# First feed-forward layer of the second token tiles: seven block products for eight in six of eight weight slabs

## The edit

In the second tile (`ti` = 1) six of the eight first-layer slabs, `n` = 2 and 3 of `p` = 0 and all four of `p` = 1, are done as seven block products, each of four matmuls for each of two row pairs: 56 matmuls for 64. DVE makes four sums of the token blocks once a stage (`token_sums`), four sums of each slab (`weight_sum`), and six joins a slab (`join`); ACT copies six partial results a slab out of PSUM (`copy`). The sum slabs take places in the same turn of three buffers. The norms that follow a second tile are made earlier: for attention at the start of `p` = 0 (ACT squares, POOL sums) with the variance in its second layer, and for the next sequence in the second layer of `p` = 0, with squares summed by PE and tokens by DVE; POOL no longer does this in `p` = 1. The order of the first two slabs in `p` = 0 becomes two slabs for one token half, then two for the other.

```diff
 def quads(st, seq, ti, p):
 
-    if ti == 1 and p == 0:
-        return [(n, nh) for nh in range(2) for n in range(3)] + [(3, 0), (3, 1)]
+    if ti == 1:
+        return [(n, nh) for nh in range(2) for n in range(2)] if p == 0 else []
     if fresh(st, seq, ti) and p == 0:
...
 FEED = [(seq, st, idx) for seq in range(BPC) for st in ("f1", "f2") for idx in range(16)]
-RAW_POS = (0, 1, 2, 0, 1, 0, 2, 1)
-SUM_POS = {4: 2, 5: 1, 6: 0, 7: 2}
+SEVEN = {(0, 0): (), (0, 1): (), (1, 0): (2, 3), (1, 1): (0, 1, 2, 3)}
+PLACES = [("raw" if k == 0 else "sum", ti, p, n) for ti in range(2) for p in range(2) for n in range(8)
+          for k in range(2 if n >= 4 or n in SEVEN[ti, p] else 1)]
+PLACE_NO = {key: c for c, key in enumerate(PLACES)}
+assert len(PLACES) % 3 == 0
...
 
+L1_PRODUCTS = ((0, "M1"), (1, "M1"), (0, "M5"), (0, "M6"), (1, "M6"), (1, "M5"), (0, "M2"), (0, "M7"), (1, "M7"), (1, "M2"),
+               (0, "M4"), (1, "M4"), (0, "M3"), (1, "M3"))
+L1_FACTORS = {"M1": ("raw", 0, 0, "B", 0, 0), "M2": ("raw", 4, 0, "B", 4, 0), "M3": ("sum", 3, 0, "B", 4, 1),
+              "M4": ("raw", 4, 1, "T", 3, 0), "M5": ("sum", 1, 0, "T", 0, 0), "M6": ("sum", 0, 0, "T", 1, 0),
+              "M7": ("sum", 2, 0, "T", 2, 0)}
+L1_BANK = {"M1": (0, 3), "M6": (0, 3), "M7": (0, 3), "M4": (0, 3), "M2": (1, 4), "M5": (2, 7), "M3": (2, 7)}
+
...
                         even_row((seq, st, 8 * p + n), half)
                 norms = next_norms(st, seq, ti)
-                if p == 0 or norms is None:
+                if norms is None:
                     return
                 a, b = norms
-                if slot == 17:
+                if ti == 1 and p == 0 and a[0] == "at":
+                    for n, half in ((a, 0), (b, 1)):
+                        if slot == 34 + 7 * half:
+                            ln_squares_sum(*n, half)
+                            ln_mean(*n)
+                if ti == 1 and p == 0 and a[0] == "f1":
+                    if 36 <= slot < 44:
+                        ln_square(*a, slot - 36)
+                    if 50 <= slot < 58:
+                        ln_square(*b, slot - 50)
+                    if slot in (45, 53):
+                        ln_mean(*norms[slot == 53])
+                if p == 0:
+                    return
+                if ti == 0 and slot == 17:
                     ln_squares_sum(*a, 0)
                     ln_mean(*a)
-                if slot == 29:
+                if ti == 0 and slot == 29:
                     ln_squares_sum(*b, 1)
                     ln_mean(*b)
                 if a[0] == "f1" and a[2] == 0:
...
+            def seven(st, seq, ti, p, n):
+
+                f, t0 = (st, seq), ti * NT
+                wt, sums = wb[place("raw", st, seq, ti, p, n)], place("sum", st, seq, ti, p, n)
+                for pr, m in L1_PRODUCTS:
+                    kind, u, r, other, v, nh = L1_FACTORS[m]
+                    b = L1_BANK[m][pr]
+                    bank_free(b)
+                    if kind == "raw":
+                        weights(st, seq, ti, p, n, 0)
+                    else:
+                        pe.wait_ge(g["ssum"].sem, g["ssum"].at((f, ti, p, n, SUMS[u])))
+                    if other == "T":
+                        pe.wait_ge(g["xsum"].sem, g["xsum"].at((f, "T" + str(v + 1))))
+                    else:
+                        normed(pe, st, seq, t0 + nh * 512, CC - 1)
+                    for c in range(4):
+                        if kind == "raw":
+                            c0 = (u + c) * 512 + (2 * pr + r) * 128
+                            w = wt[:, c0:c0 + 128]
+                        else:
+                            c0 = c * 256 + pr * 128
+                            w = quarter(sums, u)[:, c0:c0 + 128]
+                        i = pe.matmul(ps[b][:, :], w, xt(v, c) if other == "T" else xsl(st, v + c, t0 + nh * 512),
+                                      start=(m in ("M1", "M2", "M5") and c == 0), stop=(c == 3),
+                                      skip_group_check=(m not in ("M1", "M2", "M5")))
+                    i.then_inc(g["l_mm"].sem, g["l_mm"].up((f, ti, p, n, pr, m)))
+                    row = 2 * pr
+                    freed[b] = {"M1": ("copy", (f, ti, p, n, pr, "M1")), "M6": ("copy", (f, ti, p, n, pr, "M6")),
+                                "M7": ("copy", (f, ti, p, n, pr, "M7")), "M4": ("gelu", (f, ti, p, n, 0, row + 1)),
+                                "M2": ("gelu", (f, ti, p, n, 0, row)), "M5": ("join", (f, ti, p, n, pr, "M5")),
+                                "M3": ("gelu", (f, ti, p, n, 1, row))}[m]
+
...
+                        for n in SEVEN[ti, p]:
+                            seven(st, seq, ti, p, n)
                         for j in range(4):
                             n = 4 + j
...
+            def seven(f, ti, p, n, before):
+
+                def copy(pr, m):
+                    k = {"M1": 0, "M6": 2, "M7": 4}[m] + pr
+                    no = EV_NO[f, ti, p, 0, 0] + k
+                    if n == SEVEN[ti, p][0]:
+                        act.wait_ge(g["rap"].sem, g["rap"].at(EV_KEYS[no - NE]))
+                    else:
+                        act.wait_ge(g["join"].sem, g["join"].at((f, ti, p, n - 1, pr, {"M1": "M2", "M6": "M3", "M7": "M5"}[m])))
+                    act.wait_ge(g["l_mm"].sem, g["l_mm"].at((f, ti, p, n, pr, m)))
+                    act.copy(evt[no % NE][:, :], ps[L1_BANK[m][pr]][:, :]).then_inc(
+                        g["copy"].sem, g["copy"].up((f, ti, p, n, pr, m)))
+
+                def gelu(n, pr, m):
+                    nh, r = {"M2": (0, 0), "M4": (0, 1), "M3": (1, 0), "M5": (1, 1)}[m]
+                    i = 2 * pr + r
+                    hc = 8 * n + 4 * p + i
+                    if nh == 1 and pr == 0 and n >= 2:
+                        act.wait_ge(g["tsum"].sem, g["tsum"].at((f, ti, p, n - 2, "T4")))
+                    if m == "M4":
+                        act.wait_ge(g["l_mm"].sem, g["l_mm"].at((f, ti, p, n, pr, m)))
+                    else:
+                        act.wait_ge(g["join"].sem, g["join"].at((f, ti, p, n, pr, m)))
+                    src = evt[(EV_NO[f, ti, p, 0, 0] + 4 + pr) % NE] if m == "M5" else ps[L1_BANK[m][pr]]
+                    act.activation(h_place(n, nh, i), src[:, :], AF.Gelu, bias=b1c[:, hc:hc + 1]).then_inc(
+                        g["gelu"].sem, g["gelu"].up((f, ti, p, n, nh, i)))
+
+                if before is not None:
+                    gelu(before, 0, "M3")
+                copy(0, "M1")
+                if before is not None:
+                    gelu(before, 1, "M3")
+                copy(1, "M1")
+                copy(0, "M6")
+                copy(1, "M6")
+                copy(0, "M7")
+                copy(1, "M7")
+                gelu(n, 0, "M2")
+                gelu(n, 0, "M4")
+                gelu(n, 0, "M5")
+                gelu(n, 1, "M4")
+                gelu(n, 1, "M5")
+                gelu(n, 1, "M2")
+                if n == 3:
+                    gelu(n, 0, "M3")
+                    gelu(n, 1, "M3")
...
+                if norms is None:
                     return
                 a, b = norms
+                if ti == 1 and p == 0 and a[0] == "at":
+                    if slot < 8:
+                        square_ahead((st, seq), ti, *a, slot)
+                    elif slot < 16:
+                        square_ahead((st, seq), ti, *b, slot - 8, a)
+                    for n, half in ((a, 0), (b, 1)):
+                        if slot == 36 + 7 * half:
+                            ln_musq(*n)
+                        if slot == 41 + 7 * half:
+                            ln_rstd(*n)
+                if ti == 1 and p == 0 and a[0] == "f1":
+                    if 34 <= slot < 42:
+                        ln_square(*a, slot - 34)
+                    if 48 <= slot < 56:
+                        ln_square(*b, slot - 48)
+                    if slot == 46:
+                        ln_musq(*a)
+                    if slot == 52:
+                        ln_rstd(*a)
+                    if slot == 54:
+                        ln_musq(*b)
+                if ti == 1 and p == 1 and a[0] == "f1" and slot == 47:
+                    tokens("f1", a[1])
+                if p == 0 or ti == 1:
+                    return
                 if 2 <= slot < 10:
...
-                            "S4": (quarter(raw, 1), quarter(sums, 0), ALU.subtract)}[what]
+                    if old[3] >= 4 or old[3] in SEVEN[old[1:3]]:
+                        dve.wait_ge(g["ssum"].sem, g["ssum"].at((f,) + old[1:] + ("S4",)))
+                sig, key = out_of_place(f, old, u)
+                dve.wait_ge(g[sig].sem, g[sig].at(key))
+                if n >= 4:
+                    a11, a12, a21, a22 = (quarter(raw, i) for i in range(4))
+                    out, s1, s2 = quarter(sums, u), quarter(sums, 1), quarter(sums, 0)
+                else:
```

(115 more changed lines are left out.)

82 lines of the change are left out of this document (45 added, 37 removed).

## The program it belongs to

```python
def _L0_ffn_ref(x, W1, b1, W2, b2, scale):
    B, S, D, H = (4, 2048, 1024, 4096)
    lt = jax.lax.dynamic_slice_in_dim(x, 1, 16, axis=1)
    even, odd = lt[:, ::2, :], lt[:, 1::2, :]
    m1 = (even[:, :4, :, None] * odd[:, :4, None, :]).reshape(x.shape[0], H, D)
    m2 = (even[:, 4:, :, None] * odd[:, 4:, None, :]).reshape(x.shape[0], D, H)
    h = jnp.einsum('bsd,hd->bsh', x, W1) + scale * jnp.einsum('bsd,bhd->bsh', x, m1) + b1
    h = jax.nn.gelu(h, approximate=False)
    return jnp.einsum('bsh,oh->bso', h, W2) + scale * jnp.einsum('bsh,boh->bso', h, m2) + b2

x = x + 0.5 * _L0_ffn_ref(_layernorm(x), W1, b1, W2, b2, scale)
x = x + _L0_attn_ref(_layernorm(x), gamma, w_qkv, w_out)
x = x + 0.5 * _L0_ffn_ref(_layernorm(x), W1, b1, W2, b2, scale)
```

## The kernel as it stood

| what | us |
|---|---|
| median of three runs | 2710.82 |
| the profiled execution | 2706.01 |
| its span on the slowest core | 2704.4 |
| PE busy | 2575.0 (95%) |
| DVE busy | 1676.4 (62%) |
| ACT busy | 1204.8 (45%) |
| POOL busy | 764.0 (28%) |
| first-layer matmuls (L574, 4096 of them) | 907.3 |
| second-layer matmuls (L600, 3584 of them) | 787.8 |
| granted TensorE clock, mean of the eight cores | 0.986 to 0.990 |

### Profiler output for the unedited kernel

One profiled execution on the slowest core, in us unless ns is written; L12 is line 12 of the kernel. 1 busy time (PEld: TensorE's weight loads), 2 busy tenths in 40 slices (PEclk: granted clock), 3 DMA queues, 4 the chain that ended last, 5 costly groups with the idle time before them and its releaser, 6 DMA issues.

```text
span 2704.4 us, 42048 instructions; the slowest of 8 cores (2696.1 to 2704.4 us)
## 1 busy us (share of the span) xinstructions
PE 2575.0 (95%) x12430; PEld 1141.4 (42%) x12430; DVE 1676.4 (62%) x2194; ACT 1204.8 (45%) x1967; POOL 764.0 (28%) x605
## 2 busy tenths in 40 slices
PE   4999999999998999999999999999999989999999
PEld 1444444434443444444444444444444433444444
DVE  5677336847667767743676773385665767677323
ACT  3334334457776333433532533434676742253332
POOL 0156246200000104634632651650000020266113
PEclk8999999999999999999999999999999999999999
DMA  6795221201001158562177742223111103674323
GB/s 179 222 286 188 88 101 63 48 17 32 17 1 48 63 187 264 188 218 103 69 249 255 259 156 78 78 64 47 17 17 17 45 19 125 203 255 170 121 94 109
DMA packets 58069, 321.73 MB, mean 119 GB/s; under 512 B 6528, under 2 KB 6656, under 8 KB 25088
## 3 DMA queue, kind: packets, MB, share of 16 engines
q1 hardware_dynamic: 43648, 281.29, 31.6%
q0 software_dynamic: 14208, 37.75, 6.3%
HBM read 251.92 MB, written 83.89 MB: 124 GB/s over the span
## 4 chain that ended last, share of the span: by engine, by line
PE 77%; DVE 10%; issue 5%; POOL 3%; DMA 2%; ACT 1%; DVEq 0%; SPq 0%; POOLq 0%; ACTq 0%
PE ps L574 27%; PE ps L600 24%; PE ps L663 6%; PE ps L706 4%; PE ps L659 4%; PE ps L720 4%; POOL tC L1354 2%; DMA xn<-wall 2%; PE ps L630 2%; DVE wb L1071 2%; PE ps L523 1%; PE ps L737 1%; DVE tA L1303 1%; DVE xn L1032 1%; PE ps L480 1%
## 5 line engine op out<-in xcount | busy, mean ns | idle before, releaser
L574 PE MATMUL ps<-xn,wb 128*128 128x512 bf16 x4096 | 907.3, 382 | 20.5 <-DVE wb L1071 13.9
L600 PE MATMUL ps<-arena,wb 128*128 128x512 bf16 x3584 | 787.8, 379 | 4.9 <-DVE R L1131 4.9
L574 PEld LDWEIGHTS ps<-xn,wb 128*128 128x128 bf16 x4096 | 401.8, 98 | 524.7 <-issue 57.4
L873 ACT ACTIVATE arena<-ps,small 128x512 bf16<-128x512 f32 x512 | 349.6, 687 | 526.4 <-PE ps L574 526.0
L600 PEld LDWEIGHTS ps<-arena,wb 128*128 128x128 bf16 x3584 | 350.7, 98 | 440.7 <-issue 25.9
L1388 POOL TENSOR_TENSOR R<-R,pb 128x512 f32<-128x512 f32 x192 | 253.9, 1326 | 737.0 <-ACT pb L891 676.0
L1071 DVE SCALAR_TENSOR_TENSOR wb<-ps,oddc,xn 128x512 bf16<-128x512 f32 x504 | 341.6, 742 | 165.2 <-PE ps L523 94.4
L969 ACT ACTIVATE pb<-ps,negm 128x512 bf16<-128x512 f32 (+3 forms) x640 | 369.4, 622 | 127.8 <-PE ps L706 72.2
L1103 DVE TENSOR_TENSOR wb<-wb 128x1024 bf16<-128x1024 bf16 x256 | 213.7, 875 | 81.3 <-PE ps L600 76.4
L1114 DVE TENSOR_TENSOR arena<-arena 128x1024 bf16<-128x1024 bf16 x64 | 49.5, 773 | 343.6 <-ACT arena L873 343.6
L663 PE MATMUL ps<-xn,wb 128*128 128x512 bf16 x1024 | 252.6, 381 | 3.6 <-ACT arena L935 1.9
(11 more groups left out here) (108 smaller groups left out, 2304.4 us busy)
## 6 DMA issues: line engine op xcount, KB each, us to landing
xn<-wall SPq DMA_DIRECT2D x126, 1024.0 KB, 7.6
kept<-wb SPq DMA_DIRECT2D x64, 1024.0 KB, 10.0
wb<-kept SPq DMA_DIRECT2D x64, 1024.0 KB, 5.6
wb<-wall POOLq DMA_DIRECT2D x16, 1024.0 KB, 9.3
outT<-R POOLq DMA_DIRECT2D x24, 512.0 KB, 11.6
R<-xT SPq DMA_DIRECT2D x16, 512.0 KB, 13.9
R<-xT POOLq DMA_DIRECT2D x16, 512.0 KB, 18.2
outT<-R SPq DMA_DIRECT2D x16, 256.0 KB, 4.7
```

What stands on the lines that cost most here:

```text
L574: m = pe.matmul(ps[i][:, :], wt[:, cc * 512 + i * 128: cc * 512 + (i + 1) * 128], xsl(st, cc, t0 + nh * 512), start=(cc == 0), stop=(cc == ...
L600: m = pe.matmul(ps[b][:, :], wt[:, x % 2 * 512 + x // 2 * 128: x % 2 * 512 + x // 2 * 128 + 128], act_block(blk, x), start=(pos in (0, 1, ...
L873: act.activation(dst, ps[i][:, :], AF.Gelu, bias=b1c[:, hc:hc + 1]).then_inc(g["gelu"].sem, g["gelu"].up((f, ti, p, n, nh, i)))
```

## On the chip

New time over old: 0.9954, so close to no change.

The changed kernel takes 0.9954 of the time before, 95% interval 0.9937 to 0.9971. From 2710.8 us that is 2698.4 us, a gain of 12.4 us (0.46%). The profiled execution took 2700.56 us, with a span of 2699.0 us. (In some executions, of the kernel before too, one die has a lower granted clock and takes longer, so that the plain median of all runs is 2788.5 us; every time, ratio and reading here leaves such executions, or such a die, out.)

A forecast was written before the change was run, and what follows sets the result against it. TensorE was taken to set the pace in the second tiles' first layers, so removed matmuls come off the end: 2710.8 - 42 + 13 (10 of slab waits, 3 for token sums and the second norm) = 2682 us, range 2668 to 2710.

The forecast's parts named there:

- The removed matmuls: First layer of each second token tile: 56 matmuls a slab for 64, 192 fewer at 220 ns, 42 us at most.
- the 13 us for what is added: Time added back: 10 us of new waits over 24 slabs, 3 us for token sums and the second norm's earlier need.
- 0.4 us of wait a slab: New TensorE wait estimated for each seven-product slab, ACT's chain being long and DVE nearly full: 10 us over 24 slabs.
- DVE's sums are slow beside a busy POOL: DVE's 17 instructions beside a busy POOL took 23.24 us, 1.37 us each; the change moves POOL's norm work ahead.
- seven Gelus and two copies in one chain: ACT around each slab's end: 6.0 us of work standing ahead of the next slab's fourth product.
- The strongest way to the other side: DVE at 1.37 us an instruction in half the 24 slabs, each 19.2 us instead of 14.1: 2750 us; given little weight.

## Afterwards

### Why the prediction was right in direction and wrong in size

The forecast was 2682 us, 1.06% faster, in a range from 2668 to 2710 us. The measured time, 2698.4 us, lies in the range and within 2%, but the gain is 12.4 us where 29 us were forecast.

**The removed matmuls were sized rightly.** The forecast took 192 matmuls at 220 ns, 42 us. A layer without waits shows 215.8 ns each, 41.4 us.

**The step that failed is the 13 us for what is added.** It was counted as if ACT and DVE had only the slabs' own work, at its mean speed in the kernel before: 0.4 us of wait a slab, and 3 us for the token sums and the earlier need of the second norm. The slabs' own waits are indeed short: in the last feed-forward stage, which makes no norms, the two first layers took 52.40 and 48.89 us, 0.6 us each over the 51.8 and 48.3 us of their matmuls. What the sum left out is the norm work that the change puts into the same stretches. **The main cause of the small gain is this: the seven-product slabs leave DVE no slack beside POOL's norm sums, and ACT none between two slabs, and the next norms' work in these places makes TensorE wait in three of the four stages. With POOL's norm sums made tiny and one ACT norm step moved behind the slabs, the kernel took 2677.7 and 2679.1 us, 32 us under the kernel before, where the change as it stands gained 12.** Added up from the runs (41.4 us of matmuls, and 7 us that the norms' new places gain by themselves, against 12.4 us measured), what is added cost about 36 us, not 13: 20 us went with the two edits, and 16 us stayed. The kernel with both edits in effect leaves POOL's sums out, so it prices that work and is no kernel to use.

- *Both `f1` stages (the feed-forward ahead of attention), 13 us.* The forecast saw that DVE's sums are slow beside a busy POOL (1.37 us each) and set it aside, since only two such slabs stand in `p` = 0, the first half of the hidden units. Two were enough: DVE comes to them with the norm's application, four token sums, four weight sums and eight activation sums queued ahead of the first join, and beside POOL each of these activation sums takes up to 1.75 us where it takes 0.68 us alone. The Trainium skill, "SBUF — State Buffer", section "Who interferes with whom", says that a DVE instruction with two SBUF inputs contends with a GpSimd instruction that reads SBUF, and that one with at most one SBUF input, outside the two-port modes, does not. The trace agrees: the joins, with one input from PSUM, took 0.69 us in either case. So the first join is late, TensorE waits 3.1 us, and then its granted clock is 0.50, the 1.2 GHz level, for 3.4 us. With POOL's sums on 8 columns the first layer of `p` = 0 fell from 59.3 to 52.75 us in both stages and the kernel took 2683.7 to 2686.7 us. With the token sums alone made small, the join's wait went and 1.7 us stayed for a copy that stands behind POOL's last sum of squares.
- *The first `f2` stage (the feed-forward behind attention), 6 us.* The root of the next sequence's second norm (logarithm, exponential and two table loads of 1.28 us: 4.0 us of ACT) stands between the first and the second slab of `p` = 1, where the forecast itself had seven Gelus and two copies in one chain. It never came into the sum. TensorE waited 4.7 us, and the granted clock was 0.50 for 6.8 us, in which TensorE was busy for 5.6 us. ACT is busy for only 35.8 of the 56 us there, so it is the place that has no room: with this step after the fourth slab the layer fell from 56.0 to 49.5 us and the kernel took 2691.4 to 2693.8 us.

**The norms' new places were given no term, and they gain.** Without seven products, with the norms in the new places, the kernel took 2701.7 to 2706.1 us, 7 us less than before: in `p` = 1 the first layers fell from 60.0, 61.9 and 61.7 us to 55.25 us each, since the norm's own matmuls left them, and with these a wait of 2.3 to 2.6 us for POOL's token sums and the low clock behind it; against that stand 2.1 to 5.2 us more in the second layers of `p` = 0. The same POOL sums and the same 4.0 us of ACT cost TensorE nothing there. So it is the meeting of the two parts that costs, not either one: the seven products, added to the new norms, brought 2703.9 - 2698.4 = 5.5 us of 41.4. Of the 12.4 us measured, then, about 7 were luck of a kind: a gain that no term of the forecast named.

**The strongest way to the other side** was put at 2750 us, with DVE at 1.37 us an instruction in half of the 24 slabs. The mechanism was real, in 4 slabs (two in each `f1` stage); in `p` = 1, which POOL has left, the first layers of the `f1` stages took 49.5 us, 1.1 us over their matmuls.

**What stays open.** Between the kernel with both edits (2678.4 us) and the one with the norms alone (2703.9) lie 25.5 us, 16 short of 41.4. About 9 of them lie in the first layers, as short waits at the seams of the slabs: with both edits these layers take 52.4 to 53.9 us in `p` = 0 and 48.9 to 49.5 us in `p` = 1, against 51.8 and 48.3 us for their matmuls. By the median of the cores about 2 us more lie in the second layers of `p` = 0, and 4.6 us in the two stretches from the last layer of `f1` through attention (491.2 and 495.6 us, against 490.2 and 492.1 with the norms alone). What makes these longer was not isolated.

### What to carry to other kernels

When matmuls are traded for work on other engines, add up what else stands in the same stretch, not only the new work: an engine that was idle half the time took this kernel's norms for nothing, and no longer did once the products needed it. Elementwise sums of two SBUF tiles on VectorE should be priced at their speed beside a busy GpSimd where it is busy (here 2.5 times longer), and a table load or a norm's root belongs behind the last slab, not between two. Counting a wait on TensorE, look at the granted clock behind it: here waits of 3.1 and 4.7 us cost about 1.7 and 2.8 us more, half of the 3.4 and 5.6 us that TensorE then worked at half the clock.

### What the hardware showed that was not expected

- DVE and POOL fall into step: from 309.29 us on, most of DVE's activation sums start 1.67 us apart, and POOL's six token sums from 313.98 us take 9.89 us, so 1.65 us each, one of either in turn; without POOL's sums a DVE sum takes 0.68 us, and a POOL addition of the same shape took 1.26 us shortly before, at 277.85 us.
- The cost of a TensorE wait is not its length. After 3.1 us of waiting the granted clock was 0.50 for 3.4 us, after 4.7 us for 6.8 us, with matmuls 427 ns apart for 216; after the 1.7 us wait it stayed at 1.00.
- A table load of 1.28 us costs ACT no more than that: one began at 1283.96 us, 0.02 us after a Gelu ended, and the logarithm started at 1285.26 us, 0.02 us after the load's end. The Trainium skill, "ScalarE: Activation LUTs", section "What ACT_TABLE_LOAD costs", gives about 1283 ns for the load and about 1380 ns more for a drain. The load agrees with the rows, the drain does not show in them.
